# Sync-queue loads of the front spaced two apart in an eight-core FFN, long-convolution and dequantisation kernel

### Which function is being tuned?

```python
# x: (32, 64, 1024); two layers, each adds its result to x
# layer 0: a 64x64 channel matrix chosen per batch item, then an FFN of 6-bit codes
W = weights[condition]                           # (32, 64, 64)
h = einsum('bct,bcd->bdt', x, W)
w = (unpack6(qweight) - zero_point) * scale      # (1024, 1024)
x = x + einsum('bsk,nk->bsn', h, w) + bias
# layer 1: a causal convolution along t with a kernel made from exp, sin and cos, masked by length
y = (irfft(rfft(x * mask) * rfft(kernel)) + x * mask * D) * mask
# then an FFN whose weights are looked up by bit-plane codes:
# an 8-bit table where the row's norm exceeds 64, else a 4-bit table
idx = sum(bit_p(qweight1) << p)
y_l = einsum('bsi,oi->bso', y, take(lut4, idx4)); y_h = einsum('bsi,oi->bso', y, take(lut8, idx8))
x = x + where(norm(y) > 64, y_h, y_l) + bias1
```

### What was edited?

In the sync engine's program, waits on landed loads are put ahead of issues: x load i of quads 0 and 1 waits for load i-2 of its quad, and each of most other loads of the front waits for the load about two places ahead of it. No load is added, dropped or put in another order, and quads 2 and 3 and the third residual piece are as before.

```diff
@@ load_quad(j) @@
                 for i in range(4):
                     x = ins["x"][4 * j + i]
+                    if j < 2 and i >= 2:
+                        sp.wait_ge(ld_x[j][i - 2], 16)
@@ @@
             load_quad(0)
+            sp.wait_ge(ld_x[0][2], 16)
             sp.dma_start(lut_rest[:, LUT_PIECES[1]], ins["lut"][:, LUT_PIECES[1]]).then_inc(ld_lut1, 16)
+            sp.wait_ge(ld_x[0][3], 16)
             sp.dma_start(const_all[:], ins["const_all"]).then_inc(ld_const, 16)
             load_raw(0)
+            sp.wait_ge(ld_lut1, 16)
             load_quad(1)
+            sp.wait_ge(ld_x[1][2], 16)
             load_raw(2)
+            sp.wait_ge(ld_x[1][3], 16)
             load_xt(0)
+            sp.wait_ge(ld_raw[2], 16)
             load_xt(1)
+            sp.wait_ge(ld_xt[0], 16)
             load_raw(1)
+            sp.wait_ge(ld_xt[1], 16)
             load_raw(3)
             load_quad(2)
             load_xt(2)
```

### What does the profiler show before the change?

One profiled execution on the slowest core, in us unless ns is written; L12 is line 12 of the kernel. 1 busy time (PEld: TensorE's weight loads), 2 busy tenths in 40 slices (PEclk: granted clock), 3 DMA queues, 4 the chain that ended last, 5 costly groups with the idle time before them and its releaser, 6 DMA issues.

```text
span 259.9 us, 9339 instructions; the slowest of 8 cores (251.7 to 259.9 us)
## 1 busy us (share of the span) xinstructions
PE 224.7 (86%) x4138; PEld 185.3 (71%) x4138; DVE 166.4 (64%) x380; ACT 95.2 (37%) x219; POOL 45.3 (17%) x63
## 2 busy tenths in 40 slices
PE   3648479689996897964959999999999999999995
PEld 3644475587994897964858575658568888888884
DVE  3873985959999999872835984474765694232202
ACT  3625256396445572632103118070247301012000
POOL 1005600032221402110000001600005920007000
PEclk9999777899999999985668999999999999999999
DMA  7999999987632320329989453280200001001011
GB/s 174 301 301 339 285 274 326 316 289 204 164 64 82 92 55 5 67 38 198 135 245 229 173 126 124 59 289 9 63 3 3 3 3 43 3 0 43 0 40 42
DMA packets 19016, 33.83 MB, mean 130 GB/s; under 512 B 1920, under 2 KB 14480, under 8 KB 18848
## 3 DMA queue, kind: packets, MB, share of 16 engines
q1 hardware_dynamic: 12160, 24.49, 32.2%
q10 hardware_dynamic: 6816, 8.75, 13.6%
HBM read 31.06 MB, written 2.17 MB: 128 GB/s over the span
## 4 chain that ended last, share of the span: by engine, by line
PE 56%; DVE 18%; DMA 11%; DVEq 7%; issue 5%; SPq 1%; ACT 1%; POOL 0%; ACTq 0%; POOLq 0%
PE ps L743 18%; PE ps L900 17%; PE ps L865 12%; DMA xin<-in_x 6%; PE ps L830 5%; DVE ps L996 5%; DMA lo_direct<-in_lo 4%; DVE onehot L978 3%; DVEq L995 2%; PE ps L876 2%; DVE x1t L1223 1%; DVE y_sb L1261 1%; PE ps L776 1%; DVE lo_direct L960 1%; DVE front L938 1%
## 5 line engine op out<-in xcount | busy, mean ns | idle before, releaser
L743 PEld LDWEIGHTS ps<-bd,onehot 128*128 128x128 fp8e4 x3072 | 82.7, 98 | 25.8 <-issue 18.0
L743 PE MATMUL ps<-bd,onehot 128*128 128x36 bf16 x3072 | 86.0, 181 | 16.9 <-issue 7.1
L996 DVE COPY_PREDICATED ps<-hi_words,ps 128x384 f32<-128x384 uint8 (+1 forms) x132 | 50.7, 387 | 37.1 <-PE ps L743 29.7
L579 ACT ACTIVATE w<-ps 128x96 f32<-128x96 f32 (+1 forms) x88 | 16.9, 244 | 113.8 <-DVE ps L996 113.5
L900 PE MATMUL ps<-xc,w_hi 128*128 128x512 f32 (+1 forms) x144 | 42.6, 373 | 0.0
L830 PE MATMUL ps<-ht,q_t 128*128 128x256 f32 x256 | 38.0, 308 | 3.0 <-issue 1.6
L830 PEld LDWEIGHTS ps<-ht,q_t 128*128 128x128 f32 x256 | 35.3, 212 | 4.4 <-ACT q_t L546 1.8
L865 PE MATMUL ps<-strips,x1m 128*32 128x512 f32 (+3 forms) x336 | 32.4, 487 | 0.0
L447 POOL TENSOR_TENSOR w_lo<-w,w_hi 128x1024 fp32r<-128x1024 f32 x8 | 19.2, 2431 | 72.9 <-ACT w_hi L605 72.9
L900 PEld LDWEIGHTS ps<-xc,w_hi 128*128 128x128 f32 x144 | 26.1, 189 | 4.4 <-issue 0.2
L900 PE MATMUL ps<-xc,w_lo 128*128 128x512 f32 (+1 forms) x72 | 26.3, 366 | 0.0
(11 more groups left out here) (127 smaller groups left out, 198.6 us busy)
## 6 DMA issues: line engine op xcount, KB each, us to landing
strips<-kpad SPq DMA_DIRECT2D x14, 512.0 KB, 7.7
xin<-in_x SPq DMA_DIRECT2D x8, 512.0 KB, 16.3
w<-in_x SPq DMA_DIRECT2D x8, 512.0 KB, 10.2
q_raw<-in_q SPq DMA_DIRECT2D x4, 768.0 KB, 14.7
lo_direct<-in_lo ACTq DMA_DIRECT2D x2, 960.0 KB, 12.1
lo_words<-in_lo_top ACTq DMA_DIRECT2D x8, 192.0 KB, 4.8
lo_words<-four_dram ACTq DMA_DIRECT2D x8, 192.0 KB, 5.2
hi_words<-in_hi ACTq DMA_DIRECT2D x10, 144.0 KB, 4.8
```

What stands on the lines that cost most here:

```text
L579: last = a.activation(w1[:, l, t:t + 2, s], view[:, :, :, leaf], ACT.Copy)
L743: last = mm(ps[:, 4 + 2 * u + i, k * GO * LW:(k + 1) * GO * LW], onehot[c % 2][:, k, t + i, :], bd[c % 2][:, part, k, :], start=(part == 0 ...
L996: last = v.copy_predicated(view[:, :, :, 0:w], masks[:, l].unsqueeze(3).to_broadcast([P, 2, k, w]), view[:, :, :, w:2 * w])
```

### What were the times without the change?

| what | value |
|---|---|
| time, median of 3 runs | 263.72 us (263.12 to 264.21) |
| span of the profiled execution (core 7, the slowest) | 259.9 us |
| its own time | not listed apart from the three above |
| spans of the 8 cores | 251.7 to 259.9 us |
| granted TensorE clock, median of die 0 / die 1 | 0.957 / 0.949 |
| busy: PE, DVE, ACT, POOL | 86%, 64%, 37%, 17% |
| chain that ended last: PE, DVE, DMA | 56%, 18%, 11% |
| HBM read, written | 31.06 MB, 2.17 MB |

### What did the forecast say?

Early chain: quad 0 of x and the third lo_direct load, with VectorE and TensorE between. lo_direct 2.0 us quicker, issued 0.4 us later, gives 1.6 us; 70% kept is 1.1 us: 263.72 - 1.1 = 262.6 us, range 260.3 to 265.2 us.

### What happened to the run time?

Run time went up by 2.0%.

| | before | after |
|---|---|---|
| time, median of 4 runs each | 263.42 us (263.04 to 264.21) | 270.06 us (267.61 to 271.96) |
| ratio after to before | | 1.0202, 95% interval 1.013 to 1.0273 |
| profiled execution: its own time, span of its slowest core | not listed, 259.9 us (core 7) | 269.36 us, 267.5 us (core 6) |
| first tile of layer 0 done on VectorE, mean of 8 cores | 54.25 us | 58.54 us |
| seventh tile done, mean of 8 cores | 81.1 us | 87.1 us |

The change makes the kernel 2% slower. The tile times are the starts of VectorE's writes of x1t.

A forecast was written before the change was run, and what follows sets the result against it.

The forecast's parts named there:

- Quad 0 of x would be about 0.4 us later: Front of the sync queue: quad 0's fourth load, issued when the second has landed, may lose 0.4 us to a short gap.
- The table piece, constants, codes and residual would land later: Sync queue's other front loads: landing later, but needed well after they had landed before; nothing expected from them.
- a load's worth of packets is nearly always left when a landing is seen: Sync queue during quad 0: a load's worth of packets nearly always still queued at a landing, from 4.2 us per load.
- The third lo_direct load, on ScalarE's queue, would be some 2 us quicker: ScalarE's queue, load issued at 32.34 us: shorter sync backlog takes 2.0 us off its 11.28 us; VectorE starts 1.6 us earlier.
- The strongest way to the other side: Every wait idles engines for a round trip: quad 0 2 us later, lo_direct no quicker, about 265.7 us; slower by over 0.5%: 0.26.

### Why was the prediction wrong?

The main cause of the measured 2%: with each load of the sync queue held back until the load about two places ahead has landed, the queue runs dry, and the DMA engines idle between a landing and the full flow of the loads issued on it. From 20 to 30 us the mean rate of the eight cores fell from 325 to 210 GB/s, so the second load of layer 0's codes landed at 46.2 us in place of 34.6 us (core 6 in both kernels), VectorE stood 6.7 us for it, and the first tile was done 4.3 us later in the mean of the cores. By the first convolution group the cores were 6.2 us late in the mean, the slowest core 7.7 us against the slowest before, and the remaining 108 us were as before.

Point by point:

- **Quad 0 of x would be about 0.4 us later: right.** TensorE started mixing at 20.5 us in the mean of the cores, against 20.0 us. Up to there ScalarE's queue has loads of its own in the engines, and the mean rate over the first 20 us fell only from 257 to 237 GB/s.
- **The table piece, constants, codes and residual would land later, but had slack, so nothing was put down for them: this is the step that failed.** The slack was real, 3.9 us for the second code load, but the delay was never worked out; it was 11.6 us on core 6. It grows from load to load, because every pause of the queue pushes back all loads behind it. Quad 1 of x, for which no term was put down either, became late too: its mixing started 2.8 us later in the mean of the cores. I had also carried one estimate too far: that a load's worth of packets is nearly always left when a landing is seen. It rested on 4.2 us for each 512 KB load, which is the pace while two queues share the engines (and was a little short: the 16.81 us run from the fourth load's issue to its landing, and from the first issue, at 1.64 us, it was 18.2 us). Alone on them the sync queue moved 325 GB/s, at which 512 KB are gone in 1.6 us, while after the issue of a code load at 21.09 us the stream was full only at about 25 us.
- **The third lo_direct load, on ScalarE's queue, would be some 2 us quicker behind a shorter backlog: right, and worthless here.** It took 9.1 us in place of 11.5 us in the mean of the cores (8.5 and 11.8 us on core 6), but VectorE was already held up by the code load and reached it at 48.8 us. With the waits on the residual pieces and the last two code loads alone, the load took 7.8 us in place of 11.3 us (core 1), the first tile was done 3.2 us earlier in the mean, and the kernel took 261.68 us against 262.19 us, a ratio of 0.9956 with an interval that just reaches 1. Waits can also go with a slower one: with those on quad 0, the table piece and the constants alone, it took 12.8 us in the mean, and it was what VectorE waited for, 4.3 us, on the slowest core.
- **The strongest way to the other side, a round trip with idle engines at every wait: the right mechanism in the wrong place.** I had let it act on quad 0 and so came to 265.7 us; it acted on the loads of 20 to 46 us, and the kernel took 270.06 us.

How far this is shown: with the waits on quad 0, table piece and constants alone the kernel took 264.66 us (+1.0%), with those on quad 1 and the second code load alone 264.68 us (+0.9%), with both 268.9 us (+2.35%, interval 1.2 to 3.5%), and with the same rule four places apart 262.61 us (+0.4%, interval 0.0 to 0.8%), at 295 GB/s. So the distance of two makes the loss, and most of it comes from the waits up to the second code load. Whether the two groups of waits cost more together than their sum of 1.8% is not settled. A reason why they might is read from the traces, not isolated: a delay costs only beyond 3.9 us of slack, which is spent once. Which late load carries how much of the loss is not isolated either. With the whole change VectorE waited 3.3 to 8.0 us for the second code load on all eight cores, but quad 1 of x was late beside it, and with the waits on quad 0, table piece and constants alone the slowest core waited for the lo_direct load and not for the code load. A kernel with that code load alone taken out of the late stretch was not tried. A second, smaller effect is seen in two traces only: with the last waits in, quads 2 and 3 were late, the stores of the four-bit words took 5.9 to 8.6 us in place of 4.2 to 5.1 us, and the seventh tile came 28.6 us behind the first in place of 26.9 us.

The Trainium skill, in DMA: Bandwidth & Descriptors, section "Anatomy of one DMA — SWDGE (gpsimd) path", puts about 2.0 us, fixed, and bytes over 436 GB/s on a DMA issued from GpSimd. As an estimate from that page of the Trainium skill, two loads of 512 KB in flight would each take 3.2 us and move some 330 GB/s together, so hardly anything would be lost; the loads here are issued by the sync engine and the measurement decides: 210 GB/s. The advice on the same page of the Trainium skill, under "Rules for kernel authors", to issue a DMA early and wait on its semaphore late, agrees with the trace: issued 17.6 us ahead of its landing (core 6 before), the table piece was waited for by no engine.

### What carries over to other kernels?

Spacing the loads of a queue by landings takes away the cover for the time from issue to full flow: keep enough loads in flight that what remains in the engines outlasts a landing, a wait and that time (here four places apart, most of the loads 0.5 to 0.8 MB, cost 0.4% with an interval from 0.0 to 0.8%; two cost 2%), and count at the rate of the stretch in which the queue is alone. When a change delays a stream, work out the delay of the last load in it against its slack, not that of the first. Holding back loads that have much slack, and only those, does let another queue's urgent load through (7.8 us in place of 11.3 us); that it shortened the kernel is not shown beyond the noise.

### What did the runs show of the hardware?

- From the issue of a 768 KB load that goes into 512 pieces of 1.5 KB to a full stream 3.9 us passed (core 6 after; 21.09 to 25.0 us), although three loads with 1.8 MB were issued by 23.1 us; in between the engines moved little but the constants. Those, 163 KB issued at 20.71 us, began to flow after about 1 us and landed after 2.3 us. What makes the difference was not tested.
- A load on one queue is slowed by the backlog of the other: 960 KB on ScalarE's queue took 11.3 us behind a deep sync queue and 7.8 us where that queue was held to two loads, on the same core (11.5 and 8.3 us in the mean of the eight cores).
- TensorE's granted clock stayed low for longer where TensorE had waited: on core 6 it was 0.51 from 30 to 40 us before and 0.50 after, near the lower level of 1.2 GHz. From 40 to 50 us it was 0.97 before, close to 2.4 GHz, and the mixing of quad 1 took 2.19 us; after, where TensorE had waited 2.8 us for that quad, it was 0.55 and the mixing took 3.64 us. That the wait is the cause is not shown: on one core of the kernel before this mixing took 3.64 us as well, without such a wait. Whether the 1.4 us lay on the chain is not shown either.
